# Spreading GpSimd's weight splits over the first blocks, and three smaller reorderings, in a convolution and windowed-attention kernel

### What is the reference?

```python
# x: 16 x 512 x 128. Stage 1: layer norm, long convolution over the tokens, residual
def attn_ref(x, delta, alpha, beta, gamma, omega):
    p, a = sigmoid(delta), sigmoid(alpha)
    q = 1.0 - p * a                                     # (128, 16, 1)
    kernel = p * beta * exp(arange(512) * log(q))
    k = einsum('dnl,dn->dl', kernel, gamma * sqrt(1 / 16))
    return irfft(rfft(x^T, 1024) * rfft(k, 1024))[..., :512]^T + x * omega
# Stage 2, two layers: local attention (8 heads of 64, window 64), gated MLP
def layer(x, wqkv, qs, ks, wo, lg, lb, w1, b1, w2, b2):
    q, k, v = split(shift_token(x) @ wqkv, 3)           # 128 -> 3 * 512
    q, k = rotary_xpos(l2norm(q) * qs, l2norm(k) * ks)
    x = x + local_attention(q, k, v) @ wo
    h = layernorm(shift_token(x)) * lg + lb
    a, g = split(h @ w1 + b1, 2)                        # 128 -> 2 * 341
    return x + (a * gelu(g)) @ w2 + b2
x = x + attn_ref(layernorm(x), ...)
x = x + ffn_ref(layernorm(x), ...)                      # the two layers above, in order
```

### Which lines change?

GpSimd's splits of w1 (both layers) and of layer 1's wqkv leave the prologue and become `later_low`, one split in each of the slots 1 to 5, last in the slot and so ahead of the next slot's `scale_k`. ScalarE copies the first weights ahead of the taps. The addition of `carry` to the second span's image becomes `conv_sum`, two slots later and behind `input_low` of block 0; the bias shift moves behind `conv_own`. `hold_clock` makes 13 constant products in place of 8, and `hold_score` adds 6 between the transposes of block 0 and its scores.

```diff
--- before.py
+++ after.py
@@ -57,14 +57,14 @@
 SP_ORDER = [("shift_in", 0), ("store", 8), ("mlp_in", 5), ("shift_v", 2)]
 PE_ORDER = [("values", 4), ("mlp_up", 6), ("score", 2), ("transpose_out", 4), ("transpose_in", 0), ("hold_clock", 0), ("conv_back", 1),
             ("transpose_p", 3), ("project_qk", 0), ("project_out", 4), ("project_v", 0), ("mlp_down", 6),
-            ("transpose_qk", 1), ("mlp_transpose", 5)]
+            ("transpose_qk", 1), ("hold_score", 1), ("mlp_transpose", 5)]
 ACT_ORDER = [("softmax_exp", 3), ("copy_v", 1), ("square", 1), ("mlp_high", 6), ("copy_qkt", 2), ("mlp_gelu", 6),
              ("input_high", 0), ("copy_out", 4), ("copy_p_low", 3)]
 DVE_ORDER = [("rotate_q", 3), ("mlp_mean", 8), ("add_attention", 7), ("conv_mean", 4), ("rotate_k", 3),
              ("mlp_add", 9), ("mlp_low", 8), ("sum_squares", 3), ("normalise_out", 6), ("mlp_hidden", 8),
-             ("maxima", 4), ("conv_own", 0), ("input_low", 2), ("conv_add", 3), ("mlp_stats", 7), ("copy_p_high", 5)]
+             ("maxima", 4), ("conv_own", 0), ("bias_shift", 0), ("input_low", 2), ("conv_sum", 2), ("conv_add", 3), ("mlp_stats", 7), ("copy_p_high", 5)]
 POOL_ORDER = [("scale_k", 1), ("mlp_rstd", 5), ("norm_z", 1), ("mlp_norm", 5), ("add_q", 0), ("add_k", 0),
-              ("mlp_bias", 5), ("norms", 0), ("rstd_z", 0)]
+              ("mlp_bias", 5), ("norms", 0), ("rstd_z", 0), ("later_low", 0)]
 SLOTS = TOTAL + max(lag for order in (SP_ORDER, PE_ORDER, ACT_ORDER, DVE_ORDER, POOL_ORDER) for _, lag in order)
 
 
@@ -78,7 +78,7 @@
 PAIR_ORDER = (0, 2, 1, 3)
 Z_READY = {r: 2 * i + k + 1 for i, pair in enumerate(PAIR_ORDER) for k, r in enumerate((2 * pair, 2 * pair + 1))}
 WARM = 7
-WARM_BACK, WARM_BIAS, WARM_SHIFT, WARM_FIRST = 4, 3, 6, 8
+WARM_BACK, WARM_BIAS, WARM_SHIFT, WARM_FIRST, WARM_SCORE = 4, 3, 6, 13, 6
 
 
 def build_program(nc, T):
@@ -410,6 +410,11 @@
                 if m == 0:
                     keep_warm(WARM_FIRST, p_qk)
 
+            def hold_score(m, b, l, r):
+                if m == 0:
+                    need(pe, image_done, 1)
+                    keep_warm(WARM_SCORE, p_s)
+
             def shift_bias():
                 pe.wait_ge(w1_ins, 16 * LAYERS)
                 pe.wait_ge(b_in, 16 * 2)
@@ -585,7 +590,7 @@
                 last.then_inc(down_mm, 1)
 
             steps = {f.__name__: f for f in (
-                conv_back, hold_clock, transpose_in, project_qk, project_v, transpose_qk, score, transpose_p, values,
+                conv_back, hold_clock, hold_score, transpose_in, project_qk, project_v, transpose_qk, score, transpose_p, values,
                 transpose_out, project_out, mlp_transpose, mlp_up, mlp_down)}
 
             def counted(name):
@@ -636,8 +641,8 @@
                 act.wait_ge(w1_ins, 16 * LAYERS)
                 nc.scalar.activation(w1[:, 0, l, :, 0:HID], w1_in[:, l], ACT.Copy).then_inc(w1_hi, 1)
 
+            wqkv_high(0)
             copy_taps()
-            wqkv_high(0)
             for l in range(LAYERS):
                 w1_high(l)
             wqkv_high(1)
@@ -823,6 +828,9 @@
                     multiply(1, 0)
                     need(dve, product_done, 3)
                     combine(image[:, 1]).then_inc(combined, 1)
+
+            def conv_sum(m, b, l, r):
+                if m == 0:
                     need(dve, combined, 2)
                     nc.vector.tensor_tensor(image[:, 1], image[:, 1], carry[:, :, :], ALU.add).then_inc(image_done, 1)
 
@@ -866,8 +874,9 @@
             for i in (2, 3):
                 pair_mean(i, 0)
 
-            def shift_biases():
-
+            def bias_shift(m, b, l, r):
+                if m:
+                    return
                 dve.wait_ge(lb_mm, 1)
                 dve.wait_ge(b_in, 16 * 2)
                 rest = HID - (HT - 1) * P
@@ -996,7 +1005,7 @@
                 nc.vector.tensor_tensor(total, total, ffn, ALU.add).then_inc(mlp_added, 1)
 
             steps = {f.__name__: f for f in (
-                conv_own, conv_add, conv_mean, input_low, rotate_q, rotate_k, sum_squares, maxima, copy_p_high, normalise_out, add_attention,
+                conv_own, conv_sum, bias_shift, conv_add, conv_mean, input_low, rotate_q, rotate_k, sum_squares, maxima, copy_p_high, normalise_out, add_attention,
                 mlp_stats, mlp_mean, mlp_low, mlp_hidden, mlp_add)}
 
 
@@ -1009,7 +1018,6 @@
             add_span(0)
             for i in range(2):
                 pair_mean(i, 1)
-            shift_biases()
             for t in range(SLOTS):
                 run_slot(t, DVE_ORDER, steps)
 
@@ -1068,10 +1076,11 @@
             for i in range(2):
                 pair_rstd(i, 1)
                 pair_norm(i, 1)
-            for l in range(LAYERS):
-                w1_low(l)
-            for part in range(3):
-                wqkv_low(1, part)
+            def later_low(m, b, l, r):
+                if 1 <= m < 3:
+                    w1_low(m - 1)
+                elif 3 <= m < 6:
+                    wqkv_low(1, m - 3)
 
             def add_q(m, b, l, r):
                 need(pool, q_rot, m + 1)
@@ -1142,7 +1151,7 @@
                 if m < 2:
                     pair_norm(2 + m, 1)
 
-            steps = {f.__name__: f for f in (rstd_z, norm_z, add_q, norms, add_k, scale_k, mlp_rstd, mlp_norm, mlp_bias)}
+            steps = {f.__name__: f for f in (rstd_z, norm_z, add_q, norms, add_k, scale_k, mlp_rstd, mlp_norm, mlp_bias, later_low)}
             for t in range(SLOTS):
                 run_slot(t, POOL_ORDER, steps)
 
```

### What does the profiler show before the change?

The page is one execution under the profiler, slowest core; times in us unless marked ns, Lnnn a source line. Parts: engine busy times, 40 slices in busy tenths (PEclk is TensorE's granted clock), DMA queues, the critical chain, the costliest instruction groups (busy, mean ns, idle before and its releaser), DMA issues. The chain is left out here.

```text
span 268.6 us, 6096 instructions; the slowest of 8 cores (261.7 to 268.6 us)
## 1 busy us (share of the span) xinstructions
PE 220.4 (82%) x2162; PEld 180.6 (67%) x2162; DVE 178.0 (66%) x396; ACT 147.8 (55%) x310; POOL 157.6 (59%) x157
## 2 busy tenths in 40 slices
PE   6699998694768898898989979898988987877374
PEld 2589663473656787687867758787876876766363
DVE  3913979638467787886977786697778766645221
ACT  2004200024658866969778684968869677675020
POOL 3367539657787767773795787389468558012120
PEclk9777999568589999999999997999999999999855
DMA  5979300000322001100210120021012031010100
GB/s 122 258 131 242 119 0 10 0 0 7 69 46 48 1 4 37 40 2 7 56 43 2 30 53 0 7 57 40 4 24 60 2 72 39 0 32 2 29 0 20
DMA packets 13850, 11.51 MB, mean 43 GB/s; under 512 B 6867, under 2 KB 11006, under 8 KB 13822
## 3 DMA queue, kind: packets, MB, share of 16 engines
q1 hardware_dynamic: 13822, 11.13, 17.4%
HBM read 5.83 MB, written 0.52 MB: 24 GB/s over the span
## 5 line engine op out<-in xcount | busy, mean ns | idle before, releaser
L1098 POOL TENSOR_TENSOR rn<-ss,minus_half 128x16 f32<-128x16 f32 x16 | 46.6, 2912 | 17.2 <-DVE ss L914 16.6
L691 ACT ACTIVATE pS<-p_s,nbias,rn 128x128 f32<-128x128 f32 x128 | 46.4, 473 | 0.1
L341 PE MATMUL p_qk<-wqkv,hT 128*128 128x512 f32 x96 | 29.1, 442 | 7.7 <-DVE hT L882 7.7
L1079 POOL TENSOR_TENSOR qk<-t 128x512 f32<-128x512 f32 x16 | 20.4, 1278 | 20.8 <-DVE t L893 20.8
L341 PEld LDWEIGHTS p_qk<-wqkv,hT 128*128 128x128 f32 x96 | 18.4, 205 | 14.8 <-DVE hT L882 11.6
L889 DVE TENSOR_TENSOR t<-p_qk,tab 128x512 f32<-128x512 f32 x32 | 21.9, 684 | 7.2 <-PE p_qk L341 7.2
L529 PE MATMUL p_qk<-Vs,pT 128*64 128x65 f32 x256 | 18.0, 223 | 10.5 <-ACT sq L657 10.5
L912 DVE TENSOR_REDUCE ss<-sq 128x16 f32<-128x1024 f32 x16 | 19.5, 1216 | 10.5 <-ACT sq L657 10.5
L529 PEld LDWEIGHTS p_qk<-Vs,pT 128*64 128x64 f32 x256 | 16.1, 137 | 13.7 <-issue 13.6
L649 ACT ACTIVATE hT<-p_small 128x128 fp32r<-128x128 f32 x16 | 4.5, 279 | 37.3 <-PE p_small L456 37.3
L918 DVE TENSOR_REDUCE nmax<-p_s 128x8 f32<-128x1024 f32 x16 | 19.6, 1225 | 6.8 <-PE p_s L509 6.8
(11 more groups left out here) (119 smaller groups left out, 535.0 us busy)
## 6 DMA issues: line engine op xcount, KB each, us to landing
Vs<-V SPq DMA_DIRECT2D x28, 130.0 KB, 2.4
t<-in_wqkv_dram SPq DMA_DIRECT2D x1, 768.0 KB, 8.3
hidden<-in_wqkv_dram SPq DMA_DIRECT2D x1, 768.0 KB, 8.5
outs<-in_w_dram SPq DMA_DIRECT2D x2, 341.0 KB, 13.6
x<-in_x_dram SPq DMA_DIRECT2D x4, 128.0 KB, 4.3
wave<-in_wave_dram SPq DMA_DIRECT2D x1, 512.0 KB, 5.8
back<-in_back_dram SPq DMA_DIRECT2D x1, 512.0 KB, 5.3
tab<-in_rope_dram SPq DMA_DIRECT2D x1, 512.0 KB, 12.2
```

The source lines that it names most:

```text
L341: last = nc.tensor.matmul(out, weights(a), moving(b), start=(k == 0), stop=(k == 2))
L691: last = nc.scalar.activation(pS[:, m % 2, j, :], p_s[:, j * P:(j + 1) * P], ACT.Exp, bias=nbias[:, m % 2, j:j + 1], scale=rn[:, m % 2, h: ...
L1079: nc.gpsimd.tensor_tensor(qk[:, m % 2, 0:INNER], t1[:, m % 2, 0:INNER], t2[:, m % 2, 0:INNER], ALU.add).then_inc(q_added, 1)
L1098: nc.gpsimd.tensor_tensor(rn[:, m % 2, :], ss[:, m % 2, :], minus_half[:, :], ALU.pow).then_inc(rn_done, 1)
```

### How long did it take before?

| | |
|---|---|
| time, median of 3 runs | 273.75 us |
| profiled execution, its own time | 270.36 us |
| span of its slowest core (core 4); of cores 0 to 7 | 268.6 us; 268.0, 268.1, 267.1, 261.9, 268.6, 261.7, 268.3, 267.3 |
| mean granted TensorE clock of cores 0 to 7 | 0.856, 0.856, 0.913, 0.938, 0.907, 0.944, 0.907, 0.913 |
| busy on core 4: PE, DVE, ACT, POOL | 220.4, 178.0, 147.8, 157.6 us |
| core 4, 91 to 240 us: PE busy, clock | 130.49 of 149 us, 0.99 |
| core 0, 91 to 240 us: PE busy, clock | 137.92 of 149 us, 0.87 |
| first taps' copy (ACT L633), first weights' copy (ACT L629) on core 4 | 19.90, 20.39 us (1.48 us long) |
| wqkv of layer 0: issued on the DMA queue, time to landing | 5.94 us, 8.3 us later |
| L1053, two splits of w1; L1048, three of wqkv of layer 1 (POOL) | 2.98 us from 41.49; 5.58 us from 44.43 |
| products of the second span (DVE L784) on core 4 | 2.48 us from 40.63 |
| second half of the combination (DVE L790) on core 4 | 1.75 us from 44.95 |
| idle time of POOL ahead of L1079, ahead of L1098, in the block from 89.56 us | 1.01, 0.98 us |

### What did the forecast say?

Bound: the block pipeline's start, with TensorE waiting and at the lower clock. Cores like core 4 gain 1.5 plus about 6 us, core 0 1 to 3, splits cost 1.5; about 5 us less gives 268.8 us, range 264.0 to 272.6.

### Did it help?

The kernel now needs 3.1% less time.

The changed kernel took 265.14 us (median of 4, 263.63 to 276.13) against 273.88 us (272.38 to 279.24) of the kernel before beside it: ratio 0.969, 95% interval 0.960 to 0.979. The profiled execution took 264.99 us (before 270.36), and the spans of its cores 258.0 to 263.2 us (before 261.7 to 268.6).

The account below looks back on a forecast made before the run.

Parts of the forecast that it names:

- GpSimd's splits beside VectorE's combination: Ahead of block 0's input: halves at 43.15 us take 1.87 us, 0.69 without the splits; about 2.2 us go.
- the input of block 0 would be ready near 44.3 us: Start of the block pipeline: VectorE has block 0's input near 44.3 us, the carry's 2.17 us addition also leaving the way.
- the 13 constant products set the start: Ahead of the first projection: products last 5.9 us, to about 47.6, so it starts only some 1.5 us before 49.15.
- the clock is the larger part: First projection and scores: with their gaps filled, cores like core 4 gain about 6 us beyond the 1.5 of earlier start.
- core 0, at a clock of 0.87 for most of its time: Core 0, 91 to 240 us: bound by TensorE, it gains perhaps 1 to 3 us and then sets the end.
- all this adds up to about 5 us, 268.8: Whole kernel, slowest core: gains less the splits' cost come to about 5 us less, 268.8 us.
- the splits inside the slots would cost 1.5 us: Five slots: a split of 1.5 to 1.9 us ahead of `scale_k`; perhaps 0.3 us each comes through, 1.5 in all.
- the earlier copy of the weights is free: Prologue: weights landed at about 14.3 us; copying them earlier pulls GpSimd's table work off VectorE's first combination, about 0.7 us.

### Why was the prediction mostly right, and where its sum missed?

The main cause of the gain is TensorE's clock: its falls cost the cores that had two of them 5.5 us of the first blocks, and the changed kernel has neither of these two. In the kernel before, TensorE was idle 3.2 us on six of the eight cores ahead of the first projection, and on four of these six the granted clock fell from its 2.4 GHz level to 1.2 GHz, with the projection of 1.65 us then taking 2.93 us; a second gap of 2.4 to 2.5 us ahead of block 0's scores took the clock down on every core. From the first projection to block 3's norms the kernel before needed 37.4 us on the cores that lost the clock twice and 33.5 on those that lost it once; the changed kernel needs 31.9 to 32.1 on all cores. So the first fall cost 3.9 us, and the second 1.6 after what the moved splits add (with the splits left in the prologue and the clock held the same stretch took 31.3). Besides, the first projection starts 1.4 us earlier in the mean. That makes 7 us on the worst cores, and the spans of the eight cores fell from 266.4 to 260.5 us in the mean (5.9). The slowest core of the profiled executions went from 268.6 to 263.2 us, the median time from 273.88 to 265.14; the difference between these 5.4 and 8.7 us is largely that the profiled execution of the kernel before, 270.36 us, was faster than any timed beside the changed kernel (272.38 or more).

The reordering alone reaches the same end. With it and the constant products (matmuls of constants that only keep TensorE busy) as before, the kernel took 265.07 us: the first projection ran at full clock and started 2.2 us earlier than in the changed kernel, which made up for the second fall. The products alone, without the reordering, gave 266.38 us. With the reordering and the 13 products ahead of the projection kept, and only those ahead of the scores left out, the stretch up to block 3's norms took 32.7 to 33.7 us, 0.8 to 1.8 more; the whole time, 268.50 us or more, rose by more than that explains, and the rest stays open.

The Trainium skill, "TensorE: Matmul & The Clock Gate", in the part on the HAM clock gate, says that the throttled clock is the default and that activity releases it; the trace agrees as far as constant products, whose results nothing uses, keep the granted clock at 1.00. Which of the gaps of 2.2 to 3.2 us takes the clock down differs between cores of one execution: with the splits back in the prologue a gap of 2.3 us took it down on three cores of eight.

Step by step:

- That GpSimd's splits beside VectorE's combination stretch it, by about 2.2 us, and that the input of block 0 would be ready near 44.3 us: right, 44.56 us on the slowest core; in the mean of the cores 5.5 us earlier than before (42.4 in place of 47.9), where 4.8 were forecast. The two halves took 1.87 and 1.75 us beside the splits and 0.69 and 0.68 without. The Trainium skill, "SBUF — State Buffer", section "SBUF: two separate sides", describes a port pair shared by VectorE and GpSimd as an exclusive lock for a whole instruction. By that rule the operations hold one another up whole; the durations agree, also where the splits were put back and ran from 39.27 to 42.73 us: the first half, at 40.79 us, took 0.69 us and the second 1.88.
- That nevertheless the 13 constant products set the start, about 1.5 us earlier than before: right, 1.4 us in the mean. From block 0's transpose to the projection it took in the mean 6.0 us in place of 6.8; 0.4 came ahead of it, between the taps' copy and that transpose, and the last 0.2 is that the taps' copy itself came earlier. The 0.4 would have been 0.8, had not two cores lost 1.6 us each there to a fall of the clock that the prediction does not have (below). With 5 products in place of 13 the projection started 3.7 us earlier still, at full clock, and the slowest core had 258.7 us in place of 263.2. So of the moved splits nothing reached the end through VectorE: with the splits back where they were and all else of the change kept, the ratio was 0.974 (0.964 to 0.983), not to be told from 0.969.
- That the clock is the larger part, about 6 us on the cores that lost it twice: right in kind and nearly in size, 5.5 us. The constant products alone, on the kernel before, gave 0.979 (0.974 to 0.984) without an earlier start. But the prediction did not see that the first fall could be avoided in two ways: moving only the addition of the carry, with 2.17 us the last thing ahead of the block's input, cut the gap to under 1 us and gave 0.979 (0.963 to 0.995) with no product added; every core then ran the first projection at full clock. The two shares do not add, because both close the same gap. With the whole reordering and the products as before, the ratio was 0.974 (0.968 to 0.980).
- That core 0, at a clock of 0.87 for most of its time, would gain only 1 to 3 us and then set the end: wrong. It took the granted clock of one execution for a property of the core. In the profiled execution after the change cores 0 and 1 had 0.951 and 0.950 where they had 0.856, and spans of 260.8 and 260.4 us; the slowest core was another one. The lower clock goes with the execution: in others of the kernel before, cores 0 and 1 had 0.919 and 0.942 (271.47 us), or cores 2 and 3 had 0.856 and 0.836 (271.96 us), and in one of the changed kernel cores 0 and 1 had 0.856 and 0.848 (276.13 us).
- That all this adds up to about 5 us, 268.8: it does not follow from the terms. 1.5 and 6 less 1.5 for the splits is 6 us for cores that lost the clock twice, and 1 to 3 less 1.5 is at most 1.5 us for core 0; the 5 lie between and no weighting is given. The slowest core gained 5.4 us between the profiled executions; that 5 comes near it is then in part luck, and the measured 265.14 us lies 3.7 below the forecast.
- That the splits inside the slots would cost 1.5 us: too much, at most about 0.6 was seen. Block 3 to block 6, the stretch with the splits of wqkv, took 28.57 us in place of 28.73 (norms to norms), and with the splits back in the prologue the cores that kept their clock were 0.6 us faster up to block 3. The first split may even have paid for itself: it delays `scale_k` of block 1, so that the keys' transposes fall into a gap of 2.3 us and cut it into 0.97 and 1.18 us. No core lost the clock there. With the splits in the prologue three of eight cores did and needed 1.0 us more; no run moves the one split alone.
- That the earlier copy of the weights is free: right, it ran from 16.32 to 17.80 us, the taps' products ended later. GpSimd's tables no longer stretch VectorE's first combination (0.69 in place of 2.83 us for its second half), but VectorE then waits 1.40 us for the transform back, so of these 2.1 us less than half can have come through.

Slowest core to slowest core, before and after: 0.75 us from the start, 5.5 from the stage up to block 3's norms, and 0.8 given back behind it, where the slowest core of the changed kernel had two dips of the clock (0.91 in 140 to 160 and in 200 to 220 us) and that of the kernel before one (0.91 in 160 to 180).

### What carries over to other kernels?

Where a pipeline starts or two stages meet, look at TensorE's idle time ahead of each product together with the granted clock behind it: a gap of 2 to 3 us cost here up to 3.9 us beyond its own length. First take away what the gap waits for; fill with constant products only what stays, and size them to end when the input comes, because once they last longer they are the path (3.5 us here). In a kernel on several cores whose clock falls by chance on some, the slowest core pays: compare the cores of one execution before trusting one, and do not take one core's clock for its nature.

### What was not expected of the hardware?

- The clock also fell with no gap: about 37 us, behind 24 products of a single column (2.6 us), the granted clock went from 1.00 to 0.50 although constant products followed at once, and 12 passes of these took 4.2 to 4.5 us in place of 2.78. This met 2 of 8 cores of the changed kernel, and 9 of 40 in the five kernels in which the bias shift and the first weights' copy were moved; in the three in which they were not, none of 24. What in the reordering brings it is not tested.
- Gaps of equal length did not always have the same end. Ahead of the first projection the kernel before was idle 3.13, 3.12, 3.18, 3.18, 3.19 and 3.12 us on cores 3, 5, 2, 4, 6 and 7; cores 3 and 5 then ran it in 1.66 and 1.65 us, the other four in 2.93. The next gap, 2.5 us, took the clock down on all of them.
- A short piece of work inside a gap can keep the clock: 2.29 us in one piece took it down on 3 of 8 cores in one variant and on 8 of 8 in another, 0.97 and 1.18 us with a transpose of 0.66 us between them on none. A gap of 2.17 us ahead of block 0's scores, in the kernel before with only the carry's addition moved, took it down on all eight.
- Cores 0 and 1 of the kernel before were at a third level, 0.81 of full speed, from 35 to about 190 us, but for the fall behind the gap ahead of the scores: their first projection took 1.86 us, between 1.65 and 2.93.
